# A feed-forward and attention chain on eight cores: one of seven products run ahead for several column groups, and an exchanged contraction order in the second feed-forward product

**Profile.** How to read it: one execution, slowest core, us unless ns; L and a number is a source line. 1 busy time by engine, 2 the same in 40 slices (tenths; PEclk the granted TensorE clock), 3 DMA queues, 4 the chain that set the end, 5 groups by cost and what they waited for, 6 DMA issues and landing times.

```text
span 4075.3 us, 70695 instructions; the slowest of 8 cores (4029.4 to 4075.3 us)
## 1 busy us (share of the span) xinstructions
PE 3269.5 (80%) x25184; PEld 2389.2 (59%) x25184; DVE 2497.8 (61%) x2981; ACT 1419.5 (35%) x3171; POOL 206.9 (5%) x424
## 2 busy tenths in 40 slices
PE   4499998893997728999765499782899999958987
PEld 1366666772665616676664266561666667845766
DVE  2765566775565666666555556566555557756667
ACT  3133333551433412333323133341333334522333
POOL 0000000000000000000001000000000000000000
PEclk8799999996999969999885699996999999979999
DMA  8377777894888995777995588898355558975798
GB/s 136 93 151 154 159 148 184 207 210 143 188 179 230 229 212 122 159 165 182 212 216 165 150 189 181 227 242 192 88 118 126 117 120 226 219 200 135 173 238 259
DMA packets 215573, 717.76 MB, mean 176 GB/s; under 512 B 18880, under 2 KB 76224, under 8 KB 160192
## 3 DMA queue, kind: packets, MB, share of 16 engines
q0 software_dynamic: 51264, 381.80, 49.2%
q1 hardware_dynamic: 163968, 331.45, 24.4%
HBM read 816.04 MB, written 182.45 MB: 245 GB/s over the span
## 4 chain that ended last, share of the span: by engine, by line
PE 59%; DMA 20%; DVE 9%; issue 5%; ACT 4%; SPq 1%; another core or an unknown queue 0%; DVEq 0%; ACTq 0%; POOL 0%; POOLq 0%
PE bk L806 37%; PE bk L901 21%; DMA x<-xs 3%; DMA xs<-x 2%; ACT fin L1084 1%; DMA xs<-qd 1%; DMA zb<-u_w3A 1%; DMA xs<-xn_w3C 1%; DMA xs<-xin 1%; DMA zb<-p_qkv 1%; ACT fin L1082 1%; DMA zb<-u_qkv 1%; DMA out<-xs 1%; DVE raw L1159 1%; DMA xs<-xn_wo 1%
## 5 line engine op out<-in xcount | busy, mean ns | idle before, releaser
L901 PE MATMUL bk<-xs,raw 128*128 128x512 f16 x4352 | 975.4, 383 | 142.9 <-DVE xs L1245 67.6
L901 PEld LDWEIGHTS bk<-xs,raw 128*128 128x128 f16 x4352 | 428.8, 99 | 640.3 <-issue 163.8
L806 PE MATMUL bk<-xs,raw 128*128 128x256 f16 x4896 | 627.3, 280 | 147.9 <-DVE wla L1114 74.2
L806 PE MATMUL bk<-xs,wlb 128*128 128x256 f16 x5440 | 662.2, 274 | 47.3 <-ACT e1b L1047 47.2
L806 PE MATMUL bk<-xs,wla 128*128 128x256 f16 x5440 | 659.9, 274 | 48.4 <-ACT e1a L1047 48.2
L806 PE MATMUL bk<-xs,wsum 128*128 128x256 f16 x3264 | 419.4, 280 | 295.7 <-DVE xs L1218 156.9
L806 PEld LDWEIGHTS bk<-xs,raw 128*128 128x128 f16 x4896 | 488.6, 100 | 222.7 <-issue 154.9
L806 PEld LDWEIGHTS bk<-xs,wlb 128*128 128x128 f16 x5440 | 532.0, 99 | 136.8 <-issue 65.1
L806 PEld LDWEIGHTS bk<-xs,wla 128*128 128x128 f16 x5440 | 529.8, 98 | 138.1 <-issue 68.0
L806 PEld LDWEIGHTS bk<-xs,wsum 128*128 128x128 f16 x3264 | 326.5, 100 | 372.5 <-issue 300.0
L1139 DVE TENSOR_TENSOR wsum<-raw 128x4096 f16<-128x4096 f16 x44 | 100.8, 2291 | 236.5 <-PE bk L806 236.5
(11 more groups left out here) (127 smaller groups left out, 3510.3 us busy)
## 6 DMA issues: line engine op xcount, KB each, us to landing
raw<-w POOLq DMA_DIRECT2D x168, 1024.0 KB, 10.7
raw<-s_w12A POOLq DMA_DIRECT2D x48, 1024.0 KB, 7.3
raw<-wqkv POOLq DMA_DIRECT2D x48, 1024.0 KB, 11.4
raw<-wo POOLq DMA_DIRECT2D x32, 1024.0 KB, 11.4
raw<-s_w3A POOLq DMA_DIRECT2D x24, 1024.0 KB, 9.3
s_w12A<-raw SPq DMA_DIRECT2D x16, 1024.0 KB, 8.3
x<-fin SPq DMA_DIRECT2D x32, 512.0 KB, 6.4
x<-xs SPq DMA_DIRECT2D x32, 512.0 KB, 8.0
```

Source lines behind the costliest of these rows:

```text
L806: r = t.matmul(ps, wt[:, woff + 128 * c:woff + 128 * c + 128], mv[:, c], start=(first and c == 0), stop=(c == 7), skip_group_check=not first)
L901: r = t.matmul(ps, W[:, o:o + 128], xb[:, kk, c], start=(kk == 0 and c == 0), stop=(kk == 1 and c == 7))
```

**Timings so far.**

- time, median of 3 runs: 4070.88 us (4049.06 to 4072.97)
- span of the profiled execution, core 7, the slowest: 4075.3 us (cores: 4029.4 to 4075.3)
- PE (TensorE matmul) busy: 3269.5 us, 80%
- DVE (VectorE) busy: 2497.8 us, 61%
- ACT (ScalarE) busy: 1419.5 us, 35%
- weight and input DMA (queue q0): 381.80 MB, 49.2% of the 16 engines' span
- DMA share from 400 to 600 us (first pass of w12A): 0.72, granted clock 1.00
- DMA share from 735 to 925 us (second pass of w12A): 0.92

**Reference program.**

```python
x = x + 0.5 * ffn(layernorm(x))        # w12 (4096 -> 8192), silu(x1) * x2, w3 (4096 -> 4096)
x = x + attn(layernorm(x))             # Wq, Wk, Wv: 4096 -> 6144; Wo: 4096 -> 4096
x = x + 0.5 * ffn(layernorm(x))        # the same w12 and w3 again
...
x12 = jnp.einsum('bsk,mk->bsm', x, w12) + b12
x1, x2 = jnp.split(x12, 2, axis=-1)
x4 = jax.nn.silu(x1) * x2
return jnp.einsum('bsm,nm->bsn', x4, w3) + b3
```

**Modification.** Product 1 of the first 9 (w12A, qkv, w12C), 5 (wo) or 4 (w3A, w3C) groups is moved ahead of everything else of its product. Those groups then run as 5, 7, 6, 4; their weight quarter a is loaded twice (`e`, then `a`), and product 1's result is read back from DRAM for product 6's sums. `build_x` makes T1 first and product 5's weight sum right behind it, ahead of the other input sums. Two `e` loads go between the third and the fourth input block. In w3A and w3C the contraction halves are exchanged, so that A, B and T1 come from the half of the gated result that is written first, and are loaded and made during the second pass of w12A and w12C. The statistics of the layernorm follow their block one unit sooner. The diff, cut (`sub_step` is one instruction of the old `sub_blocks`; `weights` is unchanged):

```diff
+LEAD = {"w12A": 9, "w3A": 4, "qkv": 9, "wo": 5, "w12C": 9, "w3C": 4}
+
+
+XBLOCK = ((0, (0, 0)), (2, (0, 1)), (3, (1, 1)), (4, (1, 0)))
+
 XSLOT = {1: 0, 5: 1, 7: 2, 6: 3, 4: 4, 2: 1, 3: 2}
+XSLOT_MID = {1: 0, 5: 3, 7: 1, 6: 2, 4: 4, 2: 3, 3: 1}
...
@@ -40,7 +47,7 @@
+            i = 7 if b == "a" and j < p.lead else last[b]
+            busy[k] = (10000 * q + p.at[(i, j)].s, p, (b, j))
     return [(b[1].nth[b[2]]) for b in busy]
...
+        p.xslot = XSLOT_MID if p.mid else XSLOT
+        p.lead = LEAD[p.name]
+        for j in range(p.lead):
+            u = Unit()
+            u.i, u.j, u.g = 1, j, 0
+            p.units.append(u)
         for j in range(p.J):
-            if j == 0:
-                order = (1, 5, 7, 6, 4)
-            else:
-                order = (5, 1, 7, 6, 4)
-            for i in order:
+            for i in (5, 7, 6, 4) if j < p.lead else (5, 1, 7, 6, 4):
                 u = Unit()
+        for j in range(p.lead):
+            p.loads.append(("e", j))
         for j in range(p.J):
-            for b in (("a", third, "d") if j == 0 else (third, "d", "a") if not p.again
-                      else (third, "a", "d")):
+            for b in (third, "d", "a") if not p.again else (third, "a", "d"):
                 p.loads.append((b, j))
...
             if u.i == 1:
-                u.zb = ZB1
+                u.zb = (ZB1, ZB6)[u.j % 2] if u.g == 0 else ZB1
             elif u.i == 5:
...
-                        for k, (kh, T) in ((0, (0, 0)), (1, (0, 1)), (3, (1, 1)), (4, (1, 0))):
+                        for k, (kh, T) in XBLOCK:
+                            if k == 4:
+                                for _ in range(2 if q else 0):
+                                    raw_load(g, n)
+                                    n += 1
                             g.dma_start(out=block4(k), in_=src[kh, T]).then_inc(xg[k], 16)
...
+                    if p.mid:
                         o = projs[q - 1]
                         sy.wait_ge(mm, o.nmm)
+                        sy.wait_ge(yst[0], 16 * o.yst[0])
+                        sy.wait_ge(yst[1], 16 * o.yst[1])
+                        sy.dma_start(out=block4(2), in_=xn[p.name][0, 1]).then_inc(xl[2], 16)
+                        for k, (kh, T) in XBLOCK:
                             sy.dma_start(out=block4(k), in_=xn[p.name][kh, T]
                                          ).then_inc(xl[k], 16)
...
+                        if p.mid and v is not None and v.g == 0 and v.j == 1:
+                            sy.wait_ge(dX, p.dxT3r)
+                            sy.dma_start(out=block4(4), in_=xn[p.name][0, 0]
+                                         ).then_inc(xl[4], 16)
+                        if p.kind == "gate" and s == p.n1 + 5:
+
+                            o = projs[q + 1]
+                            sy.wait_ge(mm, p.at[(4, p.J - 1)].mm1)
+                            sy.wait_ge(yst[0], 16 * p.yst1[0])
+                            sy.wait_ge(yst[1], 16 * p.yst1[1])
+                            sy.dma_start(out=block4(4), in_=xn[o.name][1, 1]
+                                         ).then_inc(xl[4], 16)
+                            sy.dma_start(out=block4(0), in_=xn[o.name][1, 0]
+                                         ).then_inc(xl[0], 16)
...
                         if v is not None and v.i == 1:
                             sy.wait_ge(aev, v.ev1)
-                            sy.dma_start(out=p1d[p.name][v.j], in_=zb[ZB1][:, :]
-                                         ).then_inc(zst[ZB1], 16)
+                            sy.dma_start(out=p1d[p.name][v.j], in_=zb[v.zb][:, :]
+                                         ).then_inc(zst[v.zb], 16)
+                            if p.ln and v.g == 0 and v.j == p.lead - 5:
+
+                                sy.wait_ge(dX, p.dxD)
+                                sy.dma_start(out=xn[p.name][1, 1], in_=block4(3)
+                                             ).then_inc(xst[0], 16)
+                            if p.ln and v.g == 0 and v.j == p.lead - 3:
+
+                                sy.wait_ge(dX, p.dxC)
+                                sy.dma_start(out=xn[p.name][1, 0], in_=block4(4)
+                                             ).then_inc(xst[1], 16)
+                        if v is not None and v.i == 5 and v.j < p.lead:
+
+                            if v.j:
+                                sy.wait_ge(zst[ZB1], 16 * p.st4[v.j - 1])
+                            else:
+                                for o in (1, 2):
+                                    w = p.at[(1, p.lead - o)]
+                                    sy.wait_ge(zst[w.zb], 16 * p.st1[w.j])
+                            sy.dma_start(out=zb[ZB1][:, :], in_=p1d[p.name][v.j]
+                                         ).then_inc(zld[ZB1], 16)
...
-                            due = p.by.get(s - 4, [])
+                            due = p.by.get(s - 3, [])
...
-                            for b in p.by.get(s - 3, []) if p.stat else []:
+                            for b in p.by.get(s - 2, []) if p.stat else []:
...
+                    if j < p.lead:
+                        v.wait_ge(zld[ZB1], 16 * p.ld1[j])
+                    else:
+                        v.wait_ge(aev, p.at[(1, j)].ev1)
                     v.tensor_add(z[:, :], z1[:, :], z[:, :]).then_inc(dU, 1)
                     v.wait_ge(dU, p.U[("U2", j)])
-                    v.wait_ge(zst[ZB1], 16 * p.st1[j])
+                    if j >= p.lead:
+                        v.wait_ge(zst[ZB1], 16 * p.st1[j])
                     v.tensor_add(z1[:, :], z[:, :], z5[:, :]).then_inc(dU, 1)
...
+            def early_step(v, o, i):
+
+                if i == 0:
+                    v.wait_ge(xl[0], 16 * o.xl[0])
+                    v.wait_ge(xl[4], 16 * o.xlB)
+                if i < 4:
+                    c = slice(2048 * i, 2048 * i + 2048)
+                    v.tensor_sub(block4(3)[:, c], block4(4)[:, c], block4(0)[:, c]
+                                 ).then_inc(dX, 1)
+                else:
+                    sub_step(v, 3, o.dxT1r, i - 4)
 
...
+                if p.mid:
+                    weights(v, p, p.at[(5, 0)])
+                    v.wait_ge(xl[2], 16 * p.xl[2])
+                    v.wait_ge(mm, projs[q - 1].nmm)
+                    v.tensor_sub(block4(1), block4(2), block4(4)).then_inc(dX, 1)
+                    v.wait_ge(dX, p.dxT3r)
+                    v.tensor_add(block4(2), block4(1), block4(0)).then_inc(dX, 1)
+                    sub_blocks(v, 1, p.dxT2r)
+                    v.wait_ge(xl[4], 16 * p.xl[4])
+                    v.tensor_sub(block4(4), block4(4), block4(2)).then_inc(dX, 1)
+                    sub_blocks(v, 2, p.dxT4)
+                    return
+                if p.ln:
+                    norm(0, 0, p.dxA)
+                    norm(2, 1, p.dxB)
+                    v.wait_ge(dX, p.dxB)
                 else:
-                    v.wait_ge(xl[1], 16 * p.xl[1])
+                    v.wait_ge(xl[0], 16 * p.xl[0])
+                    v.wait_ge(xl[2], 16 * p.xl[2])
+                v.tensor_sub(block4(1), block4(2), block4(0)).then_inc(dX, 1)
+                sub_blocks(v, 1, p.dxT1r)
+                weights(v, p, p.at[(5, 0)])
+                if p.ln:
+                    norm(3, 1, p.dxD)
+                    v.wait_ge(dX, p.dxD)
+                else:
                     v.wait_ge(xl[3], 16 * p.xl[3])
-                    v.wait_ge(xl[0], 16 * p.xl[0])
-                    v.wait_ge(xl[4], 16 * p.xl[4])
-                v.tensor_sub(block4(2), block4(3), block4(1)).then_inc(dX, 1)
+                v.tensor_sub(block4(2), block4(3), block4(2)).then_inc(dX, 1)
+                if p.ln:
+                    norm(4, 0, p.dxC)
+                    v.wait_ge(xst[0], 16 * p.nxst)
                 v.wait_ge(dX, p.dxT3r)
-                v.tensor_sub(block4(1), block4(1), block4(0)).then_inc(dX, 1)
-                sub_blocks(v, 1, p.dxT1r)
-                if p.ln:
-                    v.wait_ge(xst[0], 16 * p.nxst)
-                    v.wait_ge(xst[1], 16 * p.nxst)
                 v.tensor_add(block4(3), block4(2), block4(0)).then_inc(dX, 1)
                 sub_blocks(v, 2, p.dxT2r)
-
+                if p.ln:
+                    v.wait_ge(xst[1], 16 * p.nxst)
+                else:
+                    v.wait_ge(xl[4], 16 * p.xl[4])
                 v.tensor_sub(block4(4), block4(4), block4(3)).then_inc(dX, 1)
                 sub_blocks(v, 3, p.dxT4)
...
+                    build_x(v, p, q)
                     for s in range(nu + 4):
                         u = p.units[s - 1] if 0 < s <= nu else None
                         if u is not None:
                             v.wait_ge(mm, u.mm1)
-                        if s + 1 < nu and s > 0:
+                        if s + 1 < nu and s > p.lead - 1:
                             weights(v, p, p.units[s + 1])
...
+                        i, odd = divmod(s - p.n1 - 8, 2)
```

(134 more changed lines are left out.)

78 lines of the change are left out of this document (38 added, 40 removed).

**Forecast.** It took the kernel as bound by TensorE inside a product and by inputs and VectorE sums between products. Terms: 54 - 14 - 26 - 110 - 5 + 52 + 4 = 45 us slower, 4115 us, range 4050 to 4160.

**Outcome.** Change in run time: +4.5%.

The changed kernel took 4245.15 and 4248.79 us against 4049.06 to 4072.97 us for the kernel before: slower by the ratio 1.0453 (95% interval 1.0405 to 1.0501). Timed again beside the experiments it gave 1.0461 (1.0425 to 1.0498). In some runs of either kernel the cores of one die are held at a lower clock (with them the median of the changed kernel is 4304.25 us), so these runs are left out, and the times of the experiments, where cores 4 to 7 were often so held, are those of the slowest of cores 0 to 3, medians over the runs in which these cores were not.

The account below looks back on a forecast made before the run.

Parts of the forecast that it names:

- The hole: Lead groups, between products 5 and 7: without product 1 (6.9 us) TensorE waits 5.3 us, so each moved product saves 1.6 us.
- The clock behind the hole: Lead groups: clock lost after each short idle may take back part of the saving, an estimated 14 us.
- 54 - 14 = 40 us: 34 lead groups: 54 us saved by the moved product 1s, less 14 us for clock lost after short idles.
- The layernorm starts: Later product 7 from VectorE's wait for c and d or extra loads: 26 us lost in w12A, 55 each in qkv and w12C.
- The starts of w3A and w3C: Input waits of 29.9 and 23.7 us vanish, last blocks still late; product 7 about 26 us sooner in each, 52 gained.
- the 4 us from the earlier statistics: Layernorm statistics made earlier: 4 us gained.
- slower by over 1%: Whole kernel: outcome given chance 0.52, against 0.36 for within 1% and 0.12 for faster by over 1%.

**Why the prediction had the sign and missed the size.**

The forecast was 4115 us, 45 us slower, in a range of 4050 to 4160; measured were 4245 us, a ratio of 1.045. Slower was right, the size was a quarter of what came.

**The main cause.** 34 product 1s were taken out of the one place where they hid the remaking of the weight sum that products 5 and 7 share, and put into the starts, and each product 1 that runs ahead brought an extra 1 MB load with it, 40 in all. In the old place each left a hole of 5.34 us in which TensorE is idle, and behind it a stretch at a granted clock of 0.50 and then 0.68 that costs up to 2.9 us: in w12A 8.1 us against the 6.9 us of the product itself, so groups follow each other every 34.1 us instead of 32.9 and nothing comes back. That hole alone, put into the kernel before, cost 242 us; filling it with product 4 in 27 groups of the changed kernel took 168 of its 196 us away. At the starts the extra loads held up everything else that used the DMA: with all but the first of them left out in each of w12A, qkv, wo and w12C, and every product 1 still run ahead, 167 of the 196 us went (155 of 187 on cores 4 to 7, which have four runs instead of one). Each repair alone brings the kernel within 28 to 32 us of before, since against the two losses stands what the change gains, the idle time at the starts that product 1s fill. A kernel with both repairs was not run.

**The hole.** That a moved product leaves a hole of 5.3 us in place of 6.9 us of work was foreseen, and is exact: the trace shows 5.34 us in group after group.

**The clock behind the hole.** This is the term that was mis-sized, and the step of the forecast that failed first. It was given 14 us over 34 groups, 0.4 us each; measured behind single holes it is 1.3 to 2.9 us, mostly 2.3 or more. With it the sign turns: the first passes, forecast to gain 54 - 14 = 40 us, lost 16.4, so all that stands against the 54 us comes to 2.1 us a group. A price of 2.8 us in every group would have lost 41; the cheaper holes, and other waits that the holes shorten, in w3A above all, make up for the rest. The row that had the price was in hand: the first group of w12A showed 16 matmuls in 3.57 us behind the same 5.34 us of idleness. Whether the hole or the 55 us of idleness ahead of that group was the reason, this one row does not say; the kernel before with the holes put in does, with 3.2 to 3.6 us behind every one of them, in w12A with 35 us of nearly unbroken work ahead. The Trainium skill, "TensorE: Matmul & The Clock Gate", section "HAM oscillation — how this bites in real kernels", describes a kernel that pays the slow restart again after every wait; the trace agrees, with a granted clock of 0.50 and 3.37 us from start to start for 16 matmuls that take 1.75 at full clock.

**The layernorm starts.** Forecast: 26 us lost in w12A, 55 each in qkv and w12C, and 5 in wo. Measured: 27.6, 58.3, 47.1 and 3.6 us. The sizes were right, and so was that eight more loads, 6.2 us each by the forecast, stand ahead of c and d, the weight quarters of product 5's sum. The reason as it was put, VectorE standing in the sum while it could norm the next block, was only half of it: with that sum moved behind all others the kernel took only 27 us less, since the stores of the normed blocks then waited among the same loads, 23 us in w12A. It is the traffic, not the place of the wait. The Trainium skill, "DMA: Bandwidth & Descriptors", section "Issuing engines are not separate DMA queues", states that DMAs of all issuing engines run on the same 16 DMA engines and interleave; the trace agrees, with stores issued by SyncE held 25 and 34 us among loads issued by GpSimd, and free again (waits of 0.8 and 3.2 us) once those loads were left out.

**The starts of w3A and w3C.** Forecast: 26 us gained in each. Measured: 10.7 and 8.2. The waits for the input, 29.9 and 23.7 us, did vanish. The step that failed is that then only the late last input blocks would hold up product 7. TensorE waited 17.4 and 12.3 us in w3A for evacuations by ScalarE, whose buffers were held by stores that SyncE, working in order, could not issue before the last gated results were stored and the input sum T3 was made.

**The second passes.** They stood in no term. They cost 33.9 us, 15.1 and 19.1 of them in w12A and w12C, where two input blocks of the next product are now loaded and its first sums made: right behind the two loads VectorE waited 16 us for a small read. The cost belongs to the exchange: these two passes take 245 to 249 and 231 to 235 us in every kernel that has it, the one with a single product 1 ahead in the four other products too, and 228 to 233 and 215 to 219 us in the kernel before and in that kernel with the holes put in. Whether the loads or VectorE's added sums make it was not tried apart.

In numbers: 29 us more at the starts than summed, 56 in the first passes, 34 in the second passes, and the 4 us from the earlier statistics not seen as such: 123 us, against the 168 us between the two profiles less the 45 of the forecast, 123.

The chance given to slower by over 1%, 0.52, was too small once the matmuls behind the first hole are read for what they show.

**What to carry to other kernels.**

Before moving work into an idle stretch, ask what that work hides where it stands: here a product of 6.9 us was all that covered 5.3 us of weight sums, and a different plain product could have covered them. Price a new wait of TensorE with the slow matmuls behind it, read from the same wait elsewhere in the trace. And count the loads that the moved work needs at its new time: a start that looks idle on TensorE can be a start at which the DMA is full, and moving the engine's wait then only renames it.

**What the runs showed of the hardware.**

An idle stretch of 5.34 us costs 1.3 to 2.9 us behind it even in the middle of dense work. In w12A of the changed kernel, at its 393 us, 16 matmuls of 256 columns ran at a granted clock of 0.50, the 1.2 GHz level (3.57 us instead of 1.91), and the next 24 took 3.96 us instead of 2.78, at a mean of 0.68.

With the hole filled, TensorE is without idle time from 200 to 450 us, and the granted clock is 0.89 to 0.91 there: 0.81 in the stretch from 347.0 to 354.3 us, where 16 matmuls take 2.27 us, and 1.00 from 334.4 to 342.0, where they take 1.91. In the kernel with the exchange alone, on the same core and chip, with some 0.6 us of idleness in every group, it was 1.00 from 300 to 500 us. So a part of what a perfectly filled stretch should give, by the 32.9 us of a group less the 6.9 of product 1, was taken back by the clock: 27.8 us a group instead of 26.0. The Trainium skill, "TensorE: Matmul & The Clock Gate", section "Seeing it yourself", names a peak-current limit that takes a whole die to 13/16 of 2.4 GHz when three of its cores run dense matmuls. The slow stretches here fit it (a granted clock of 0.81, and 8 matmuls in 1.05 us from start to start instead of 0.87), but the kernel before ran all eight cores at 98% busy and a granted clock of 1.00 from 400 to 600 us, so what decides between the two was not found.
